# First sequence's LayerNorm scale and offset on ScalarE, its last four blocks turned by DMA

## The edit

ScalarE computes 1/std and -mean/std of blocks 0 to 15 (the offset from -mean, which VectorE writes); GpSimd's chain is left for blocks 16 to 31. Blocks 12 to 15 are split on ScalarE and GpSimd into two bf16 halves in rows and turned by DMA, two transposes each; they use room of other tiles (`parts_at`). TensorE's order puts two of the last group's V products and the broadcast of the kernel's scale ahead of its Q projection. The loads of blocks 16 to 19 wait for the low halves of blocks 12 to 15 and stand behind the DMA transposes in SyncE's queue.

```diff
+DMAT = 12
...
+    parts_at = [nc.lookup_mloc(t).addr for t in (xio_t, G[1], xin[4], xin[5])]
+    xh = [nc.alloc_sbuf_tensor_at(f"xh{i}", [128, D], BF16, offset=at)
+          for i, at in enumerate(parts_at)]
+    xl = [nc.alloc_sbuf_tensor_at(f"xl{i}", [128, D], BF16, offset=at + 2048)
+          for i, at in enumerate(parts_at)]
...
     def wait_xT(e, b):
-        if b < NTB:
+        if b < DMAT:
             e.wait_ge(v_xl, b + 1)
+        elif b < NTB:
+            e.wait_ge(t_y[parts(b)], 32 * ((b - DMAT) // 4 + 1))
         else:
             e.wait_ge(t_x[b % 2], 32 * ((b - NTB) // 2 + 1))
+    def parts(b):
+
+        return (b - DMAT) % 4 if b < NTB else 2 + b % 2
+
+    def part_no(b):
+
+        return b - DMAT + 1
+
...
     def load_beside(e, b):
-        if b < NTB + 4:
-            e.wait_ge(p_tx, b - 3)
-        else:
-            e.wait_ge(g_xl, b - NTB - 3)
+        e.wait_ge(g_xl, part_no(b - 4))
         e.dma_start(xin[b % 4][:, :], x_hbm[b * 128:(b + 1) * 128, :]).then_inc(ld_n[b % 4], 16)
...
         def x_transposes(b):
-            e.wait_ge(g_xl, b - NTB + 1)
-            e.wait_ge(p_f, 2 * (b - NTB) + 2)
-            e.dma_start_transpose(xT_of(xTh, b), xh[b % 2][:, :]).then_inc(t_x[b % 2], 16)
-            e.dma_start_transpose(xT_of(xTl, b), xl[b % 2][:, :]).then_inc(t_x[b % 2], 16)
+            e.wait_ge(g_xl, part_no(b))
+            if b >= NTB:
+                e.wait_ge(p_f, 2 * (b - NTB) + 2)
+            done = t_x[b % 2] if b >= NTB else t_y[parts(b)]
+            e.dma_start_transpose(xT_of(xTh, b), xh[parts(b)][:, :]).then_inc(done, 16)
+            e.dma_start_transpose(xT_of(xTl, b), xl[parts(b)][:, :]).then_inc(done, 16)
...
+                e.wait_ge(t_y[0], 32)
...
+        for b in range(12, NTB):
+            x_transposes(b)
         for b in range(NTB, NTB + 4):
             load_beside(e, b)
...
+            if 4 * g >= DMAT - 2 and g < NG:
+                wait_xT(e, 4 * g)
+                wait_xT(e, 4 * g + 1)
...
         k_proj(1)
         q_proj(2)
-        x_transposes(12)
-        x_transposes(13)
         for i in range(2):
             for j in range(2):
                 v_and_xa(2, i, j)
-        x_transposes(14)
-        x_transposes(15)
         k_proj(2)
         xa_transposes(2)
         e.wait_ge(v_kmax, 1)
-        e.wait_ge(v_xl, 15)
+        e.wait_ge(v_xl, DMAT)
         e.matmul(PS[0:1, 0:128], kmaxc[:, :], identf[:, :], start=True, stop=True,
                  is_transpose=True).then_inc(p_kt, 1)
-        q_proj(3)
+        v_and_xa(3, 0, 0)
+        v_and_xa(3, 0, 1)
         e.wait_ge(v_sc, 1)
         e.wait_ge(v_ones, 1)
         e.matmul(PS[:, 0:3], onesr[0:1, :], ksc[0:1, 0:3], start=True,
                  stop=True).then_inc(p_kb, 1)
-        for i in range(2):
-            for j in range(2):
-                v_and_xa(3, i, j)
+        q_proj(3)
+        v_and_xa(3, 1, 0)
+        v_and_xa(3, 1, 1)
         k_proj(3)
         xa_transposes(3)
         attention(0)
...
+            if 1 <= b < NTB:
+                e.wait_ge(v_mv, b + 1)
+                e.tensor_scalar(nrs[:, b:b + 1], mv[:, 2 * b:2 * b + 1], -1.0, None,
+                                Alu.mult).then_inc(v_nmean, 1)
...
         kernel_max(1)
+        kernel_max(2)
         q_low(2)
-        x_low(12)
-        x_low(13)
-        kernel_max(2)
+        kernel_max(3)
         va_low(2, 0)
         va_low(2, 1)
-        x_low(14)
-        x_low(15)
-        kernel_max(3)
         e.wait_ge(v_amax, 4)
         e.tensor_reduce(kmaxc[:, :], km[:, :], AX.X, Alu.max).then_inc(v_kmax, 1)
         k_low(2)
...
         e.reciprocal(ksc[0:1, 1:2], ksc[0:1, 0:1]).then_inc(v_inv, 1)
         e.wait_ge(v_inv, 2)
         e.tensor_scalar(ksc[0:1, 2:3], ksc[0:1, 1:2], 0.5, None, Alu.mult).then_inc(v_sc, 1)
+        va_low(3, 0)
         e.wait_ge(p_kb, 1)
         e.tensor_copy(invsc[:, :], PS[:, 0:3]).then_inc(v_is, 1)
-        q_low(3)
         e.wait_ge(v_is, 1)
         stacked_b()
-        va_low(3, 0)
+        q_low(3)
         va_low(3, 1)
         k_low(3)
         xa_copy(3)
...
         def normalize(b):
-            if b < 4:
-                e.wait_ge(a_rstd, b + 1)
-                e.wait_ge(g_nmr, b)
+            if b < NTB:
+                e.wait_ge(a_nmr, b)
             else:
                 e.wait_ge(g_inv, inverse_of(b) + 1)
             e.activation(x_row(b)[:, :], x_row(b)[:, :], Act.Identity, bias=nmr[:, b:b + 1],
...
             e.wait_ge(a_ln, b + 1)
             e.activation(rstd[:, b:b + 1], lnv[:, b:b + 1], Act.Exp, bias=0.0,
                          scale=-0.5).then_inc(a_rstd, 1)
+            if b >= 1:
+                e.wait_ge(v_nmean, b)
+                e.wait_ge(a_rstd, b + 1)
+                e.activation(nmr[:, b:b + 1], nrs[:, b:b + 1], Act.Copy, bias=0.0,
+                             scale=rstd[:, b:b + 1]).then_inc(a_nmr, 1)
         def x_high(b):
             normalize(b)
             e.wait_ge(a_xn, b)
-            if b >= NTB + 2:
+
+            if b == DMAT:
+                e.wait_ge(g_val, 1)
+            elif b == DMAT + 1:
+                e.wait_ge(g_wkl, 1)
+            elif b == DMAT + 2:
+                e.wait_ge(p_tx, 11)
+            elif b == DMAT + 3:
+                e.wait_ge(p_tx, 12)
+            elif b < NTB + 2:
+                e.wait_ge(t_y[parts(b)], 32)
+            else:
                 e.wait_ge(t_x[b % 2], 32 * ((b - NTB) // 2))
-            e.copy(xh[b % 2][:, :], x_row(b)[:, :]).then_inc(a_xh, 1)
+            e.copy(xh[parts(b)][:, :], x_row(b)[:, :]).then_inc(a_xh, 1)
...
         va_high(0, 0)
-
-        e.activation(warm[0:1, :], onesr[0:1, 0:1], Act.Tanh, bias=0.0, scale=1.0)
+        inverse(4)
         normalize(4)
+        inverse(5)
         normalize(5)
         va_high(0, 1)
         xT_high(4)
...
         e.dma_start(G[0][:, :], wo_hbm[:, :]).then_inc(ld_wo, 16)
         q_high(0)
         xT_high(5)
+        inverse(6)
         normalize(6)
         k_high(0)
+        inverse(7)
         normalize(7)
         xT_high(6)
         va_high(1, 0)
         xT_high(7)
+        inverse(8)
         normalize(8)
+        inverse(9)
         normalize(9)
         va_high(1, 1)
         xT_high(8)
         xT_high(9)
+        inverse(10)
         normalize(10)
+        inverse(11)
         normalize(11)
         q_high(1)
         xT_high(10)
         xT_high(11)
-        normalize(12)
-        normalize(13)
+        inverse(12)
+        x_high(12)
+        inverse(13)
+        x_high(13)
         k_high(1)
         e.dma_start(b_st[:, :], lbst_hbm[:, :]).then_inc(ld_b, 16)
+        inverse(14)
+        x_high(14)
+        inverse(15)
+        x_high(15)
         q_high(2)
-        xT_high(12)
-        xT_high(13)
-        normalize(14)
-        normalize(15)
         va_high(2, 0)
         va_high(2, 1)
-        xT_high(14)
-        xT_high(15)
         k_high(2)
+
+        e.activation(warm[0:1, :], onesr[0:1, 0:1], Act.Tanh, bias=0.0, scale=1.0)
+        va_high(3, 0)
+        kernel_whole(0)
+        kernel_whole(1)
         q_high(3)
-        for c in range(2):
-            kernel_whole(c)
-        va_high(3, 0)
-        for c in range(2, 4):
+        for c in range(2, 5):
             kernel_whole(c)
         va_high(3, 1)
-        for c in range(4, 7):
+        for c in range(5, 7):
             kernel_whole(c)
         k_high(3)
         kernel_whole(7)
...
-        def offset(b):
-
-            e.wait_ge(a_rstd, b + 1)
-            e.tensor_scalar(nmr[:, b:b + 1], mv[:, 2 * b:2 * b + 1], rstd[:, b:b + 1], -1.0,
-                            Alu.mult, Alu.mult).then_inc(g_nmr, 1)
...
         def x_low(b):
-            e.wait_ge(a_xh, b - NTB + 1)
-            e.tensor_tensor(xl[b % 2][:, :], x_row(b)[:, :], xh[b % 2][:, :],
+            e.wait_ge(a_xh, part_no(b))
+            e.tensor_tensor(xl[parts(b)][:, :], x_row(b)[:, :], xh[parts(b)][:, :],
                             Alu.subtract).then_inc(g_xl, 1)
...
         e.tensor_tensor(va_l[:, :], va_st, va_h[:, :], Alu.subtract).then_inc(g_val, 1)
-        offset(1)
         e.wait_ge(ld_wq, 16)
         e.tensor_copy(wq_h[:, :], G[0][:, :]).then_inc(g_wqh, 1)
         e.wait_ge(g_wqh, 1)
         e.tensor_tensor(wq_l[:, :], G[0][:, :], wq_h[:, :], Alu.subtract).then_inc(g_wql, 1)
-        offset(2)
-        offset(3)
         e.wait_ge(ld_wk, 16)
         e.tensor_copy(wk_h[:, :], G[1][:, :]).then_inc(g_wkh, 1)
         e.wait_ge(g_wkh, 1)
         e.tensor_tensor(wk_l[:, :], G[1][:, :], wk_h[:, :], Alu.subtract).then_inc(g_wkl, 1)
-        e.wait_ge(g_half, 2)
-        inverse(4)
-        inverse(5)
-        for b in range(6, NTB, 2):
-            inverse(b)
+        x_low(12)
+        x_low(13)
+        x_low(14)
+        x_low(15)
         e.wait_ge(v_wom, 1)
         e.tensor_copy(wo_h[:, :], G[0][:, :]).then_inc(g_woh, 1)
         e.wait_ge(g_woh, 1)
...
         e.wait_ge(v_is, 1)
         for c in range(NKC):
             kernel_round(c)
```

(14 more changed lines are left out.)

## The program it belongs to

```python
xn = layernorm(x)                                  # eps 1e-5
q, k, v = xn @ w_q, xn @ w_k, xn @ w_v             # 1024 -> 128
A = softmax(q @ k.T / sqrt(128))
s = ((A @ v) * head_dim_mask) @ w_o                # 128 -> 1024
w = clip(round(kernel / scale), -8, 7) * scale     # scale = max|kernel| / 7
g = silu(xn @ w + bias + (xn @ a) @ b)
y = x + s * g
```

## Where the time went without the edit

| | before |
|---|---|
| time, median of 3 runs | 621.75 us |
| the profiled execution: its time / span of its slowest core | 623.12 / 621.5 us |
| spans of the 8 cores | 616.9 to 621.5 us |
| busy, slowest core: TensorE / VectorE / ScalarE / GpSimd | 596.8 / 382.2 / 280.9 / 176.1 us |
| TensorE's share of the chain that ended last | 95% |
| TensorE busy in 0 to 20 us / 20 to 110 us | 2.3 / 88.9 us |
| the last group's Q projection begins (L353) | 87.06 us |

### Profiler output for the unedited kernel

How to read it: one execution, slowest core, us unless ns; L and a number is a source line. 1 busy time by engine, 2 the same in 40 slices (tenths; PEclk the granted TensorE clock), 3 DMA queues, 4 the chain that set the end, 5 groups by cost and what they waited for, 6 DMA issues and landing times.

```text
span 621.5 us, 13000 instructions; the slowest of 8 cores (616.9 to 621.5 us)
## 1 busy us (share of the span) xinstructions
PE 596.8 (96%) x4563; PEld 358.1 (58%) x4563; DVE 382.2 (61%) x606; ACT 280.9 (45%) x435; POOL 176.1 (28%) x209
## 2 busy tenths in 40 slices
PE   1799999999999999999999999999999999999996
PEld 1797656465555555565557666455555565555563
DVE  2687956766767677666754411466566665666564
ACT  2566526655355465553554521334443433334440
POOL 1732307133322434243244820001221111111203
PEclk9999999999999999999999999999999999999999
DMA  7894320569989999999897760185657767775566
GB/s 222 277 317 138 102 69 2 114 150 192 215 188 195 236 172 236 193 191 220 184 211 193 157 82 1 27 172 143 136 136 169 156 153 160 153 162 137 136 153 186
DMA packets 184430, 99.99 MB, mean 161 GB/s; under 512 B 170800, under 2 KB 170800, under 8 KB 183856
## 3 DMA queue, kind: packets, MB, share of 16 engines
q1 hardware_dynamic: 182064, 91.58, 65.5%
q10 hardware_dynamic: 2304, 7.60, 4.4%
HBM read 40.44 MB, written 16.78 MB: 92 GB/s over the span
## 4 chain that ended last, share of the span: by engine, by line
PE 95%; DMA 2%; DVE 1%; issue 0%; POOL 0%; ACT 0%; SPq 0%; DVEq 0%; ACTq 0%; POOLq 0%
PE W L461 18%; PE W L460 18%; PE W L482 4%; PE W L484 4%; PE W L483 4%; PE PS L441 4%; PE PS L442 4%; PE PS L440 4%; PE W L408 3%; PE W L409 3%; PE W L410 3%; PE PS L345 2%; PE W L353 2%; PE W L357 2%; PE W L355 2%; PE PS L353 2%
## 5 line engine op out<-in xcount | busy, mean ns | idle before, releaser
L460 PE MATMUL W<-q_sb,xTh 128*128 128x512 bf16 x512 | 194.0, 379 | 0.0
L461 PE MATMUL W<-q_sb,xTl 128*128 128x512 bf16 x512 | 194.0, 379 | 0.0
L1107 POOL TENSOR_TENSOR xio<-G,xio 128x1024 f32<-128x1024 f32 x31 | 73.1, 2357 | 304.4 <-DVE G L661 288.0
L935 ACT ACTIVATE A_sb<-PS,nmax 128x1024 f32<-128x1024 f32 x64 | 70.7, 1111 | 127.0 <-DVE nmax L688 127.0
L700 DVE TENSOR_TENSOR Al<-A_sb,Ah 128x1024 bf16<-128x1024 f32 x64 | 83.9, 1349 | 55.4 <-ACT Ah L911 55.4
L685 DVE TENSOR_REDUCE nm<-PS 128x1 f32<-128x1024 f32 x64 | 78.0, 1223 | 19.0 <-PE PS L442 17.1
L460 PEld LDWEIGHTS W<-q_sb,xTh 128*128 128x128 bf16 x512 | 50.1, 98 | 60.3
L461 PEld LDWEIGHTS W<-q_sb,xTl 128*128 128x128 bf16 x512 | 50.1, 98 | 60.3
L484 PE MATMUL W<-ATl,Vh 128*128 128x128 bf16 x496 | 84.7, 219 | 0.0
L483 PE MATMUL W<-ATh,Vl 128*128 128x128 bf16 x496 | 84.7, 219 | 0.0
L482 PE MATMUL W<-ATh,Vh 128*128 128x128 bf16 x496 | 84.7, 219 | 0.0
(11 more groups left out here) (147 smaller groups left out, 952.7 us busy)
## 6 DMA issues: line engine op xcount, KB each, us to landing
xio<-x SPq DMA_DIRECT2D x32, 512.0 KB, 4.2
y<-xio SPq DMA_DIRECT2D x31, 512.0 KB, 3.1
xin<-x SPq DMA_DIRECT2D x20, 512.0 KB, 5.6
xin<-x ACTq DMA_DIRECT2D x12, 512.0 KB, 4.4
arena<-kern SPq DMA_DIRECT2D x4, 1024.0 KB, 9.5
ATh<-Ah SPq DMA_TRANSPOSE x64, 3.8
ATl<-Al SPq DMA_TRANSPOSE x64, 3.7
xio<-va SPq DMA_DIRECT2D x1, 576.0 KB, 12.2
```

Of the source, the lines that this page charges most:

```text
L460: e.matmul(ps, xT_chunk(xTh, c, b), mv_, start=c == 0, stop=False)
L461: e.matmul(ps, xT_chunk(xTl, c, b), mv_, start=False, stop=False)
L935: e.activation(A_sb[:, h * 1024:(h + 1) * 1024], PS[:, h * 1024:(h + 1) * 1024], Act.Exp, bias=nmax[:, i:i + 1], scale=1.0, accum_out=asum ...
L1107: e.tensor_tensor(xio[b % 2], G[b % 2][:, :], xio[b % 2], Alu.add).then_inc(g_out, 1)
```

## Measured

New time over old: 0.9953, so close to no change.

The change took 619.0 us (median of 6 runs) against 621.17 us for the kernel before, run on the same chip. The ratio is 0.9953, with a 95% interval of 0.9938 to 0.9967: about 2.9 us, or 0.5%, faster. The profiled execution took 618.52 us, its slowest core 617.0 us.

The account below looks back on a forecast made before the run. TensorE was taken to bound the kernel after the first 21 us; 621.75 us less 3.0 for the start and 3.5 for the transposes gave 615.2 us, range 611.5 to 619.5.

Parts of the forecast that it names:

- the dense stretch behind it: TensorE's work behind the first V product: should move forward as a whole with the earlier start, counted as 3.0 us.
- The transposes' 3.5 us: Blocks 12 to 15: their transposes cost TensorE 1.75 us for each pair and leave its queue, 3.5 us less.
- The rival in the forecast: Eight DMA transposes run one after the other; Q of the last group waits until 95 us; about 627 us; no chance given.
- The start's 3.0 us: Block 1's offset follows 1/std on ScalarE; first V product at 18.21 instead of 21.38 us, 3.2 us, counted as 3.0.

Follow-up runs that it names:

- The LayerNorm part by itself: The kernel before, with 1/std and -mean/std of blocks 0 to 15 on ScalarE, all blocks still turned by TensorE: 620.1 us, ratio 0.9992.

## Looking back

### Why the gain was smaller than forecast

The forecast was 615.2 us, 6.5 us faster: 3.0 us from an earlier start and 3.5 us from transposes that leave TensorE's order. The measured gain is 2.9 us. About half of what is missing, 1.8 us, was lost to a cost that the forecast left out.

**Main cause: ScalarE's small instructions stood in front of what TensorE waits for.** The forecast counted the move of 1/std and -mean/std to ScalarE only where it helps, at block 1, and let "the dense stretch behind it ... move forward as a whole". It gave no price to the same move for blocks 4 to 11. There Ln, Exp and the product take 1.07 us of ScalarE's order for each block (38.43 to 39.50 us for block 6), between the read-out of one block and the normalization of the next, although the statistics had been ready 7 us earlier. TensorE, which did not wait there before, now waits twice in the stretch, 0.72 us for block 6 and 0.66 us for block 9. With only the chain of blocks 4 to 11 given back to the idle GpSimd, the stretch from the first Q projection to the first scores fell from 74.6 to 72.8 us and the kernel to 615.27 us, 0.9906 of the time before against 0.9953 for the change. The LayerNorm part by itself lengthens the same stretch from 76.1 to 77.85 us and ends at 0.9992, no gain that can be measured.

The Trainium skill says of the price of one such instruction, in "ScalarE: Activation LUTs", section "What ACT_TABLE_LOAD costs", that an ACTIVATE with a pointer bias takes some 280 ns and 0.83 ns for each element of a row. The trace agrees: Ln over one element took 0.30 us.

GpSimd's chain for a pair of blocks took 3.0 us in the run that gave it back (36.01 to 39.02 us, eight instructions), about 1.5 us for each block against 1.07 us on ScalarE. By duration alone ScalarE was the better place, but the chain on GpSimd held up nobody, and the kernel was faster by it.

The Trainium skill's "GPSIMD Engine Reference", section "4.1 Engine selection", sends elementwise work on a tile to VectorE and not to GpSimd, which it calls about 2 times slower for operations with two inputs. No run here set these two against each other.

**The transposes' 3.5 us: right.** With blocks 12 to 15 turned by DMA and the chain of blocks 4 to 11 on GpSimd, the stretch went from 76.1 to 72.8 us: 3.3 us, although TensorE has a new wait of 0.3 us for the kernel's scale in it. The rival in the forecast, DMA transposes that come too late, did not happen: the median from issue to landing was 4.8 us for the four high halves and 4.1 us for the four low ones, the last was issued at 79.43 us and landed 3.2 us later, and Q of the last group began at 85.67 us without a wait for them.

**The start's 3.0 us: right in kind, too large.** It came from the one core of the profile whose wait ahead of block 1 was longest, 7.6 us; the seven others waited 4.0 to 5.9 us, and that execution was itself slower (623.12 us) than the median. The first V product was forecast at 18.2 us instead of 21.38 and began at 18.26 us on the profiled core, but that is luck: it is the latest of the eight cores, the others began at 15.3 to 17.0 us, and on the mean it came 2.2 us earlier and not 3.2. On the mean of the cores the first Q projection came 2.6 us earlier with the change (24.96 to 22.39 us), and 1.75 us earlier where only the offsets of blocks 1 to 3 were moved between two kernels.

In sum: 1.5 us from the dense stretch (3.3 less 1.8 given back) and some 1.7 to 2.6 us from the start, less 0.2 us that went in the later part, are 3.0 to 3.9 us on the mean core. The spans of all eight cores agree: their mean fell from 618.0 (15 executions, beside the experiments) to 614.8 us (4 executions), by 3.2 us, which leaves 1.9 us for the start. The slowest core, which sets the time, lay 1.1 us above that mean before and 2.0 us above it with the change, so not all of the mean core's gain reaches the time. Why it lies further off is open; with so few executions it may be chance.

### What to carry to other kernels

When a short chain moves to another engine, price it at every place where it will stand in that engine's order, not only where it ends a wait: here 1.07 us of tiny instructions for each of eight blocks, on an engine that TensorE waits for, cost TensorE 1.8 us, while 3.0 us for each pair on an idle engine cost nothing. Split such a move: here the early blocks belonged on ScalarE and the middle ones on GpSimd, which made the gain twice as large (0.9906 against 0.9953 of the time before). And take the size of a wait at the start from all cores, not from the slowest core of one execution.

### What the runs showed that was not expected

An instruction of one element for each partition costs ScalarE 0.20 to 0.30 us, and a dependent chain of three with the gaps between them 1.07 us, nearly as much as normalizing a whole block of 128x1024 (1.24 us).

Moving one tiny matmul (the broadcast of the kernel's scale, behind the last group's Q projection) cost 2.3 us of the stretch at a place that seemed to have no tie to it: V of the last blocks was read out behind ScalarE's rounding back, which started some 4.5 us later, and TensorE waited 2.5 us ahead of the scores.
